# Moving the first loads and the waits around gate, projections and attention in a fused attention and merged-FFN kernel

### What does this kernel compute?

```python
xn = layernorm(x)                                     # x: 4 x 4096 x 1024, f32
# attention, 8 heads of 128, window of 16 keys back, alibi bias
q = rms_norm(xn @ wq) ; k = rms_norm(xn @ wk) ; v = xn @ wv
y = softmax(q k^T / sqrt(128) + bias) v ;  attn = y @ wo
# feed-forward with weights merged per sequence
g   = mean_s(relu(xn @ gate_w1.T + gate_b1) @ gate_w2.T + gate_b2)    # 8 numbers
mW1 = W1 + sum_e g[e] * TW1[e] ;  mb1 = b1 + g @ Tb1                  # 4096 x 1024
mW2 = W2 + sum_e g[e] * TW2[e] ;  mb2 = b2 + g @ Tb2                  # 1024 x 4096
ffn = gelu(xn @ mW1.T + mb1) @ mW2.T + mb2
out = x + attn + ffn
```

### What does the change do?

The constants are split: the identity (and ones) goes first, the ones in f32 and the mask go behind the tiles of x. The bases and first five blocks, until now issued together at tile 12, go one by one between later tiles; two further blocks go into the place of the tiles of x once these are all normalised (seven blocks and two bases ahead, 9 MB). The loads of wq, wk and wv wait tile by tile. The factors of the rms norm get a buffer each for q and k, and the logarithm is written back into its PSUM bank. Seven merges stand ahead of the first scaling and five behind each but the last; biases are merged inside the projections. The attention's first products wait for the banks and the chunk that they use, no longer for all scalings.

```diff
-    ahead = [GM[:, 2048:6144].bitcast(F32), GM[:, 6144:10240].bitcast(F32)]
+    ahead = [GM[:, 2048:6144].bitcast(F32), GM[:, 6144:10240].bitcast(F32),
+             KH[:, 0:4096].bitcast(F32), KH[:, 4096:8192].bitcast(F32)]
+    def slot1(n):
+        return (n + 2) % 3 if n < 3 else (n - 5) % 3
     def block1(n):
-        if n < 3:
-            return ring1[n]
-        return ahead[n - 3] if n < 5 else ring1[(n - 5) % 3]
+        return ahead[n - 3] if 3 <= n < 7 else ring1[slot1(n)]
...
-    lnt = T1[:, 1536:2560].bitcast(F32)
-    rb = T1[:, 2560:3584].bitcast(F32)
+    rb = [T1[:, 1536:2560].bitcast(F32), T1[:, 2560:3584].bitcast(F32)]
...
-        if n in (3, 4):
+        if n in (3, 4, 5, 6):
             sem = S["d_ah%d" % (n - 3)]
+            if n >= 5:
+                q.wait_ge(S["v_xn"], NX)
         else:
-            k = n if n < 3 else (n - 5) % 3
-            sem = S["d_blk%d" % k]
-            if n >= 5:
-                q.wait_ge(S["v_merge"], n - 4 if n < 8 else n - 2)
+            sem = S["d_blk%d" % slot1(n)]
+            if n >= 7:
+                q.wait_ge(S["v_merge"], n - 6 if n < 10 else n - 2)
...
     def sync_prog(q):
+        q.dma_start(out=cb[:, 0:256], in_=cb_d[:, 0:256]).then_inc(S["d_id"], 16)
         q.dma_start(out=cf, in_=cf_d).then_inc(S["d_cf"], 16)
-        q.dma_start(out=onesf, in_=of_d).then_inc(S["d_cf"], 16)
         for k, t in enumerate(LN_ORDER):
-            if k == 4:
-                q.dma_start(out=cb, in_=cb_d).then_inc(S["d_cb"], 16)
...
-            if k == 12:
-                for p in range(2):
-                    q.dma_start(out=base1[p], in_=s1_d[p, 0]).then_inc(S["d_base%d" % p], 16)
-                for n in range(5):
-                    load_block1(q, n)
+            if k in (15, 18):
+                p = (k - 15) // 3
+                q.dma_start(out=base1[p], in_=s1_d[p, 0]).then_inc(S["d_base%d" % p], 16)
+            if k in (20, 22, 24, 26, 28):
+                load_block1(q, (k - 20) // 2)
+        q.dma_start(out=onesf, in_=of_d).then_inc(S["d_cf"], 16)
+        q.dma_start(out=cb[:, 256:NCB], in_=cb_d[:, 256:NCB]).then_inc(S["d_cb"], 16)
         for n in range(5, 128):
             load_block1(q, n)
...
-        q.wait_ge(S["v_xn"], 8)
         for h in range(8):
+            q.wait_ge(S["v_xn"], 6 + h)
             q.dma_start(out=WQ[:, h * 1024:(h + 1) * 1024], in_=wq_d[h]).then_inc(S["d_wq"], 16)
-        q.wait_ge(S["v_xn"], 14)
         for h in range(8):
+            q.wait_ge(S["v_xn"], 15 + h)
             q.dma_start(out=WK[:, h * 1024:(h + 1) * 1024], in_=wk_d[h]).then_inc(S["d_wk"], 16)
-        q.wait_ge(S["v_xn"], 20)
         for hf in range(2):
             for k in range(4):
+                q.wait_ge(S["v_xn"], 25 + 4 * hf + k)
...
     def vector_prog(v):
...
-        n = 0
+        for n in range(7):
+            merge1(v, n)
...
+        n = 7
         for ch in range(4):
-            for _ in range(6):
-                merge1(v, n)
-                n += 1
...
-            scale_rows(v, ch, 0)
-            for _ in range(6):
-                merge1(v, n)
-                n += 1
-            scale_rows(v, ch, 1)
+            for is_k in range(2):
+                scale_rows(v, ch, is_k)
+                if ch == 1 and is_k == 0:
+                    merge_biases(v)
+                if ch < 3 or is_k == 0:
+                    for _ in range(5):
+                        merge1(v, n)
+                        n += 1
...
     def scalar_prog(a):
...
+                if ch == 0 and is_k:
+                    a.wait_ge(S["v_merge"], 7)
...
                 a.wait_ge(S["t_ssq"], r + 1)
-                if r:
-                    a.wait_ge(S["v_scale"], 2 * r)
-                a.activation(lnt, psb[4 + r % 2], AF.Ln, bias=c(C_EPS + 1)).then_inc(S["a_ln1"], 1)
+                sums = psb[4 + is_k]
+                a.activation(sums, sums, AF.Ln, bias=c(C_EPS + 1)).then_inc(S["a_ln1"], 1)
                 a.wait_ge(S["a_ln1"], r + 1)
+                if ch:
+                    a.wait_ge(S["v_scale"], 2 * (r - 1))
...
     def tensor_prog(t_):
-        t_.wait_ge(S["d_cb"], 16)
+        t_.wait_ge(S["d_id"], 16)
...
         t_.wait_ge(S["d_wv"], 128)
-        t_.wait_ge(S["a_proj"], 64)
-        t_.wait_ge(S["v_scale"], 16)
+        t_.wait_ge(S["d_cb"], 16)
         t_.wait_ge(S["v_khs"], 1)
-        t_.wait_ge(S["a_ln1"], 8)
+        t_.wait_ge(S["a_rb"], 7)
```

More of the change, by code:

```diff
@@ L139, in build_program @@
     names = (["d_x%d" % i for i in range(6)] + ["d_gw%d" % i for i in range(8)]
-             + ["d_cf", "d_cb", "d_wq", "d_wk", "d_wv", "d_base0", "d_base1"]
-             + ["d_blk%d" % i for i in range(3)] + ["d_ah0", "d_ah1"]
+             + ["d_cf", "d_id", "d_cb", "d_wq", "d_wk", "d_wv", "d_base0", "d_base1"]
+             + ["d_blk%d" % i for i in range(3)] + ["d_ah0", "d_ah1", "d_ah2", "d_ah3"]
              + ["d_b20", "d_b21"] + ["d_s2%d" % i for i in range(4)]
@@ L243, in merge1 @@
             v.wait_ge(S["d_base%d" % (p % 2)], 16 * (p // 2 + 1))
-        if n in (3, 4):
+        if n in (3, 4, 5, 6):
             v.wait_ge(S["d_ah%d" % (n - 3)], 16)
-        elif n < 3:
-            v.wait_ge(S["d_blk%d" % n], 16)
         else:
-            v.wait_ge(S["d_blk%d" % ((n - 5) % 3)], 16 * ((n - 5) // 3 + 2))
+            v.wait_ge(S["d_blk%d" % slot1(n)], 16 if n < 3 else 16 * ((n - 7) // 3 + 2))
         if n == 0:
@@ L311, in scale_rows, with merge_biases @@
                 dst = qy3[:, 4 * hf:4 * hf + 4, 512 * ch: 512 * (ch + 1)]
-            v.tensor_tensor(dst, dst, rb.unsqueeze(1).to_broadcast([128, 4, 512]),
+            v.tensor_tensor(dst, dst, rb[is_k].unsqueeze(1).to_broadcast([128, 4, 512]),
                             op=ALU.mult).then_inc(S["v_scale"], 1)
+    def merge_biases(v):
+        v.tensor_copy(s(S_MB1, 32), c(C_B1, 32)).then_inc(S["v_mb"], 1)
+        v.tensor_copy(s(S_MB2, 8), c(C_B2, 8)).then_inc(S["v_mb"], 1)
+        for e in range(E):
+            v.wait_ge(S["v_mb"], 2 * e + 1)
+            v.scalar_tensor_tensor(s(S_MB1, 32), c(C_TB1 + 32 * e, 32), s(S_G + e), s(S_MB1, 32),
+                                   op0=ALU.mult, op1=ALU.add).then_inc(S["v_mb"], 1)
+            v.wait_ge(S["v_mb"], 2 * e + 2)
+            v.scalar_tensor_tensor(s(S_MB2, 8), c(C_TB2 + 8 * e, 8), s(S_G + e), s(S_MB2, 8),
+                                   op0=ALU.mult, op1=ALU.add).then_inc(S["v_mb"], 1)
     def vector_prog(v):
-        v.wait_ge(S["d_cf"], 32)
+        v.wait_ge(S["d_cf"], 16)
         ln_stats(v, 0)
@@ L332, in vector_prog @@
                                op0=ALU.mult, op1=ALU.add).then_inc(S["v_g"], 1)
-        n = 0
-        for ch in range(4):
-            for _ in range(6):
-                merge1(v, n)
-                n += 1
[L338 to L347, removed]
-            scale_rows(v, ch, 0)
-            for _ in range(6):
-                merge1(v, n)
-                n += 1
-            scale_rows(v, ch, 1)
+        for n in range(7):
+            merge1(v, n)
+        v.wait_ge(S["v_merge"], 7)
+        v.wait_ge(S["a_sqh"], 1)
+        v.tensor_tensor(kh3[:, :, 0:HALO], psb[6][:, 0:128].rearrange("p (h t) -> p h t", t=HALO),
+                        c(C_KW, 8).unsqueeze(2).to_broadcast([128, 8, HALO]),
+                        op=ALU.mult).then_inc(S["v_kh"], 1)
+        v.wait_ge(S["a_rbh"], 1)
+        v.wait_ge(S["v_kh"], 1)
+        v.tensor_tensor(kh3[:, :, 0:HALO], kh3[:, :, 0:HALO],
+                        rbh.unsqueeze(1).to_broadcast([128, 8, HALO]), op=ALU.mult).then_inc(S["v_khs"], 1)
+        n = 7
+        for ch in range(4):
+            for is_k in range(2):
[6 more added lines that the diff above has]
+                        n += 1
         for i in range(NU + 2):
@@ L383, in vector_prog @@
                               ).then_inc(S["v_ptc"], 1)
[L385 to L393, removed]
         while n < 128:
@@ L439, in scalar_prog @@
         a.preload_act_table_set("natural_log_exp_and_others")
-        a.wait_ge(S["d_cf"], 32)
+        a.wait_ge(S["d_cf"], 16)
         for k in range(6):
@@ L478, in scalar_prog @@
                         a.wait_ge(S["t_kh"], 1)
-                        a.wait_ge(S["v_kh"], 1)
                         a.activation(sqh, psb[6][:, 0:128], AF.Square, scale=1.0 / 32.0).then_inc(S["a_sqh"], 1)
@@ L487, in scalar_prog @@
                 a.wait_ge(S["t_ssq"], r + 1)
-                if r:
-                    a.wait_ge(S["v_scale"], 2 * r)
-                a.activation(lnt, psb[4 + r % 2], AF.Ln, bias=c(C_EPS + 1)).then_inc(S["a_ln1"], 1)
+                sums = psb[4 + is_k]
+                a.activation(sums, sums, AF.Ln, bias=c(C_EPS + 1)).then_inc(S["a_ln1"], 1)
                 a.wait_ge(S["a_ln1"], r + 1)
+                if ch:
+                    a.wait_ge(S["v_scale"], 2 * (r - 1))
                 if is_k:
-                    a.activation(rb, lnt, AF.Exp, scale=-0.5).then_inc(S["a_rb"], 1)
```

(13 more changed lines are left out.)

### What does the profiler show before the change?

The page is one execution under the profiler, slowest core; times in us unless marked ns, Lnnn a source line. Parts: engine busy times, 40 slices in busy tenths (PEclk is TensorE's granted clock), DMA queues, the critical chain, the costliest instruction groups (busy, mean ns, idle before and its releaser), DMA issues.

```text
span 1286.4 us, 14257 instructions; the slowest of 8 cores (1268.7 to 1286.4 us)
## 1 busy us (share of the span) xinstructions
PE 930.1 (72%) x4528; PEld 421.2 (33%) x4528; DVE 822.1 (64%) x740; ACT 346.4 (27%) x884; POOL 21.9 (2%) x44
## 2 busy tenths in 40 slices
PE   1969997987706666699999987975564747573655
PEld 0424443433303333344444433432121313231222
DVE  3536425688779999966666761356565756566564
ACT  2536644645405555533333230000000000000000
POOL 1111000000000000000000000000000000000000
PEclk9979998988959999999999997988687888687777
DMA  9999203899886888899999995499999999989895
GB/s 222 262 259 228 73 32 109 297 300 334 305 291 238 293 293 295 290 310 336 330 327 310 318 323 182 133 314 292 294 295 331 307 295 307 312 285 307 274 316 201
DMA packets 82329, 347.93 MB, mean 270 GB/s; under 512 B 9152, under 2 KB 9408, under 8 KB 63824
## 3 DMA queue, kind: packets, MB, share of 16 engines
q1 hardware_dynamic: 67280, 319.75, 74.0%
q0 software_dynamic: 5760, 10.49, 5.5%
q10 hardware_dynamic: 9216, 16.78, 4.4%
HBM read 349.08 MB, written 8.39 MB: 278 GB/s over the span
## 4 chain that ended last, share of the span: by engine, by line
DMA 36%; PE 28%; DVE 24%; issue 9%; ACT 2%; SPq 1%; DVEq 1%; ACTq 0%; PEldq 0%; POOLq 0%
DMA ring<-s 21%; PE ps L709 13%; DMA baseB<-s 9%; DVE baseA L279 8%; DVE baseA L263 5%; PE ps L634 5%; PE ps L725 4%; DVE baseB L263 4%; DMA kh<-x 3%; PE ps L747 2%; DVE small L361 2%; DMA cb_s<-cb 2%; ACT ps L461 1%; DMA baseA<-s 1%; PE ps L562 1%
## 5 line engine op out<-in xcount | busy, mean ns | idle before, releaser
L279 DVE SCALAR_TENSOR_TENSOR baseA<-ring,small,baseA 128x1024 f32<-128x1024 f32 x128 | 164.3, 1284 | 125.8 <-DMA ring<-s 120.6
L263 DVE SCALAR_TENSOR_TENSOR baseB<-ring,small,baseB 128x2048 f32<-128x2048 f32 x56 | 131.6, 2349 | 39.0 <-DMA ring<-s 37.6
L279 DVE SCALAR_TENSOR_TENSOR baseA<-baseB,small,baseA 128x1024 f32<-128x1024 f32 x96 | 123.3, 1285 | 41.9 <-DMA baseB<-s 36.1
L263 DVE SCALAR_TENSOR_TENSOR baseA<-ring,small,baseA 128x2048 f32<-128x2048 f32 x54 | 126.8, 2348 | 29.2 <-DMA ring<-s 28.1
L577 PE MATMUL ps<-wv_s,xn 128*128 128x512 bf16 (+1 forms) x304 | 73.7, 386 | 34.2 <-DVE kh L312 32.2
L505 ACT ACTIVATE wq_s<-ps,small 112x128 bf16<-112x128 f32 (+1 forms) x152 | 53.3, 362 | 88.2 <-DVE small L361 88.2
L709 PE MATMUL ps<-xn,gm 128*128 128x512 bf16 x320 | 72.1, 390 | 0.6 <-ACT qy L516 0.6
L738 PE MATMUL ps<-qy,wq_s 128*128 128x512 bf16 x256 | 59.5, 392 | 15.0 <-DMA wq_s<-wo 11.5
L747 PE MATMUL ps<-xn,ring 128*128 128x512 bf16 x160 | 43.0, 436 | 35.4 <-DVE ring L279 35.4
L658 PE MATMUL ps<-xn,wq_s 128*128 128x512 bf16 x256 | 66.9, 411 | 0.0
L634 PE MATMUL ps<-xn,qy 128*128 128x512 bf16 x256 | 63.7, 396 | 3.8 <-ACT ps L461 2.5
(11 more groups left out here) (121 smaller groups left out, 1276.9 us busy)
## 6 DMA issues: line engine op xcount, KB each, us to landing
ring<-s SPq DMA_DIRECT2D x126, 1024.0 KB, 7.0
ring<-s SPq DMA_DIRECT2D x128, 512.0 KB, 6.6
baseB<-s SPq DMA_DIRECT2D x128, 512.0 KB, 6.4
kh<-x SPq DMA_DIRECT2D x32, 512.0 KB, 8.8
baseA<-s SPq DMA_DIRECT2D x32, 512.0 KB, 7.1
baseA<-s SPq DMA_DIRECT2D x8, 1024.0 KB, 9.1
baseB<-s SPq DMA_DIRECT2D x8, 1024.0 KB, 9.6
wq_s<-xt ACTq DMA_DIRECT2D x32, 256.0 KB, 9.1
```

The lines of the kernel that those rows point to most:

```text
L263: v.scalar_tensor_tensor(dst, block1(n), s(S_G + e), base1[p % 2], op0=ALU.mult, op1=ALU.add).then_inc(S["v_merge"], 1)
L279: v.scalar_tensor_tensor(dst, ring2[n % 4], s(S_G + e), base2[g % 2], op0=ALU.mult, op1=ALU.add).then_inc(S["v_merge"], 1)
```

### How fast was the old version?

| | us |
|---|---|
| time, median of 3 (range) | 1292.02 (1289.35 to 1299.41) |
| the profiled execution: time, span | 1288.07, 1286.4 |
| TensorE, VectorE, ScalarE busy | 930.1 (72%), 822.1 (64%), 346.4 (27%) |
| first merge starts (gate's numbers are there) | 185.41 |
| first product of the attention | 383.05 |
| first product of the first layer | 542.23 |
| first product of the second layer's part (wo) | 781.03 |

### What was predicted before the run?

Three waits, with transfers under all three, were taken to bound the changed stretches. First layer at 477 us, plus 9 given back, 277 to first output and 467 to the end make 1230 us of span, about 1234 as time (1210 to 1260).

### Did it help?

New time over old: 0.9602, so faster.

Four runs gave a median of 1244.35 us (1234.74 to 1246.87), against 1293.92 us for the kernel before beside them; the ratio is 0.9602, with an interval of 0.9537 to 0.9666, so the kernel is faster by 3.3 to 4.6%. The profiled execution after took 1234.74 us with a span of 1233.2 us. In both, the slowest core is read; where it matters, the median over the eight cores is given too. By these medians the span went from 1276.4 to 1227.0 us, 49.4 us less, which agrees with the 49.6 us between the median times.

What follows compares the result with a forecast made beforehand.

Steps and rivals of the forecast that it cites:

- The gate, forecast 24 us earlier: Start of the kernel up to the gate values: these were to come at about 161 us in place of 185.
- The hole behind the weights: In the gate, one tile of x stays 34.23 us behind 7 MB of weights; spreading loads closes some 14 us.
- The start of the gate: First transposes, waiting 19.61 us for the constants: with the identity alone in front, the gate starts about 10 us earlier.
- From there to the attention, forecast 157 us: Stretch from gate values to attention, 198 us before: 157 us, attention at 318 us, 65 us earlier than 383.
- 20 us ahead: Between gate values and attention: 20 us allowed ahead of the 35 blocks and four bases, while the ring is full again.
- 137 us for 41 MB at 300 GB/s: Before the attention: loading the 35 blocks and four bases that follow the first seven blocks takes about 137 us.
- The forecast's argument: In the projections: each half chunk had six merges in front of its scaling; afterwards 35 blocks follow, five to a scaling.
- the full ring: Ahead of the first scaling: DMA moves nothing from 150 to 180 us and little until 210, the ring being full.
- 7.23 us wait for the first factor: Ahead of the first scaling: VectorE stands 7.23 us for the first factor, after the stretch with the ring full.
- The attention was forecast to keep its length: Attention: keeps its 159 us, one merge to a unit, so the first layer starts at 477 us in place of 542.
- The 9 us that the 48 late merges were to cost: First layer: 48 merges to go in place of 42, last at 648 us, its unit ready at 639: 9 us given back.
- 477 + 9 + 277 + 467: Span: first layer's start, loss to late merges, layer start to first output, first output to end; 1230 us, 56 less.

### Why was the prediction right?

The main cause of the measured gain lies ahead of the attention, in two halves. The gate's numbers came 18.2 us earlier, because the first loads no longer hold TensorE up; with the first loads put back the kernel lost 19.7 us. And the stretch from there to the attention's first maximum became 33.9 us shorter: 18.6 us behind the first scaling, where 35 merges stand in VectorE's queue in place of 42, 10.4 us ahead of it, where a wait of ScalarE and TensorE is gone, and 4.9 us at the first scores. So that maximum came at 335.46 us in place of 387.58, and these 52.1 us went through the attention and both layers nearly unchanged to the end (53.2 us of span). With six merges in place of five behind each scaling the kernel lost 20.4 us, though the first layer's merges were then done just as early. The prediction had 1234 us with a range of 1210 to 1260; 1244.35 us was measured. Its path was right, three of its terms were not.

**The gate, forecast 24 us earlier: 18.2 us.** The hole behind the weights closed as said. Before, TensorE was busy 17.5 us of the 30 from 60 to 90 us, while one tile of x took 34.23 us to land behind 7 MB of weights in the same queue. After, it was busy 28.7 us there. The Trainium skill, "DMA: Bandwidth & Descriptors", section "Queues, rings and completion order", says that a DMA engine takes the descriptors of one ring in their order. The tile's 34.23 us agree with that. The start of the gate was the mis-sized term: forecast 10 us earlier, it came 4.6 us earlier (the first product at 28.11 us in place of 32.75). The identity was no longer waited for, but the tiles of x were: each of the first four transposes waits for VectorE's normalised tile, and VectorE normalises the fourth only behind the statistics of the fifth, whose transfer heads the chain with 18.30 us.

**From there to the attention, forecast 157 us: 168.3 us.** The mis-sized term was the sum of 20 us ahead and 137 us for 41 MB at 300 GB/s. To the end of the first scaling 23.6 us passed, and from there to the end of the last 144.7 us, at 280 GB/s. The forecast took transfers for the pace, with VectorE's own work hidden below them, and neither hides the other. Of the 144.7 us VectorE works 115.6 us (35 merges of 2.35 us, seven scalings of 4.49 us and the biases) and waits 27.7 us for blocks, while the load of a block waits for the merge that frees its slot, and the DMA engines are busy 0.84 of the time. Which of the two is the tighter no run separates. What is paid for is the count of merges in front of the last scaling: with seven more the first maximum came 25.1 us later (medians of the cores, 356.9 and 331.8), 3.6 us for each, of which 2.35 us are VectorE's own work. The forecast's argument, six merges ahead of each scaling becoming five, was right; its price was 7% too low.

**A wait that the prediction did not name.** It put the late first scaling down to the full ring and a 7.23 us wait for the first factor. The factor was late because ScalarE stood 9.15 us for VectorE's product of the 16 halo columns (the keys ahead of the core's half), which lay behind six merges, and TensorE stood 7.45 us for ScalarE. The change also reversed that order. With it put back, ScalarE stood 11.88 us, the first scaling came 12.4 us later and the first maximum 9.3 us later (medians of the cores); the kernel was 10.0 us slower by its ratio, in overlapping intervals. The forecast's 20 us up to the first scaling, which had taken 34.0 us, held this gain without its cause, and that it came out within 4 us is luck.

**The attention and the first layer.** The attention was forecast to keep its length, and from the first maximum to the first layer it took 154.8 us (154.7 before). Its early start is small: TensorE did the first products of two units by 304 us and then stood 34.8 us, since VectorE's last scaling ends at 335.5 us whatever TensorE has ready. What it took off the path is the 4.9 us that VectorE had waited for the first scores. The 9 us that the 48 late merges were to cost came to 2.2: from the first layer's start to the first output are 279.0 us, 276.8 before. The forecast counted the whole delay of the unit that waits for the last merge. That merge ended 167.7 us after the layer's start, some 7 us behind the unit's products, but TensorE had another unit to do meanwhile and stood 2.74 us.

**The sum.** Forecast 477 + 9 + 277 + 467 = 1230 us of span; measured 490.2 + 279.0 + 464.0 = 1233.2. The start of the first layer was 13 us late (6 us from the gate and 11 from the stretch behind it, less 4 at the first scores), the loss in the layer 7 us and the tail 3 us smaller. So errors of 13 and 10 us cancelled, and the close match of the span is luck; the profiled execution is also the fastest of its four, and the median is 10 us above it.

**What gave nothing.** With one buffer for the factors again, the first maximum came 3.1 us later by the medians of the cores and no difference in the time could be shown. The old waits ahead of the attention moved the first layer by 7.7 us; the time rose by more, 12.7 us, within overlapping intervals, and why more is open. The single losses (19.7, 20.4, 10.0 and 12.7 us) are each uncertain by several us and each measured with the rest in place; they are not shares of one sum. How much the two further blocks ahead (seven in place of five) are worth by themselves was not tried.

### What carries over to other kernels?

Where one in-order engine has both the streaming work and the step that frees the next stage, count what stands in its queue ahead of that step, and move streaming work behind it as long as the later stage has room: here seven more merges ahead of the last scaling cost 20 us, though all of them were needed in the end. Look for an engine whose first small operation waits behind a burst of another's long ones; here such a wait stopped a third engine too. Issue early weights between the inputs that are needed now, not as a burst ahead of them.

### What had not been expected of the hardware

A stand of TensorE costs beyond itself. Before it stands, at 301 us, eight products of 128x512 take 1.89 us; the first eight after 34.77 us of waiting take 3.57 us, and the granted clock from 300 to 330 us is 0.60 on average:

```profile
301.26 1.89 PE L587 MATMUL ps<-wv_s,xn 128*128 128x512 bf16 x8
...
338.37 3.57 PE L587 MATMUL ps<-wv_s,xn 128*128 128x512 bf16 x8 [34.77 <-ACT wq_s L518]
```

That average is near the lower of its two levels, 1.2 and 2.4 GHz. The Trainium skill, "TensorE: Matmul & The Clock Gate", Part 1 on the clock gate, says that the clock is halved when TensorE has been idle. The factor of 1.89 between these two rows agrees.
